# Sending the first attention maxima in two parts, and other banks for half of the value projections

## The diff under test

The maxima of the first three query tiles of the first pair (all that pass one reads, as 322 columns lie within 384) are gathered by an operation of their own (`c_mp`), turned (`c_rp`), and sent as `row_part`: the row of the first map by the SP queue, that of the second by ScalarE's queue. `row_in` of the first pair then carries the other tiles and the halo. Two products of the next pair, not five, stand ahead of pass one (`LED`), and the other eight are placed inside it. The value projections of the second half of the tokens take banks 0 and 1, and wait for `c_rp` in place of `c_row`. The fillers after most of the first maxima and the four ahead of the first scores go, others stay; loads of small parameters move up.

```diff
-LED = 5
+LED = 2
...
-            op("pe", "c_val", nb, i, after=[("dve", "c_x", nb, k) for k in range(2)] + [("pool", "w_lo", ("v",))] + [("pe", "c_row", 0)] * nb, takes=[("c_val", nb, i)])
+            op("pe", "c_val", nb, i, after=[("dve", "c_x", nb, k) for k in range(2)] + [("pool", "w_lo", ("v",))] + [("pe", "c_rp")] * nb, takes=[("c_later" if nb else "c_val", nb, i)])
...
-    for qt in range(OWN):
-        for h in range(2):
-            if not early_max(qt, h):
-                busy(("max", qt, h), 3, [("pe", "c_two", 0, qt, h)])
-    busy("rows", 4, [("pe", "c_row", 0)] + [("pe", "c_val", 1, i) for i in range(4)])
+    for qt in range(3):
+        busy(("max", qt), 3, [("pe", "c_two", 0, qt, 1)])
...
+        if m == 0:
+            op("dve", "c_mp", after=[("dve", "c_two", 0, qt, h) for qt in range(3) for h in range(2)] + [("pool", "c_fill")], took=0.15)
+            op("pe", "c_rp", after=[("dve", "c_mp")], takes=[("c_rp", 0)], took=0.12)
+            op("act", "c_rp", after=[("pe", "c_rp")], frees=[("c_rp", 0)], took=0.26)
...
+        if m in SPLIT:
+            op(part_by(m), "row_part", m, after=[("act", "c_rp"), ("dma", "c_stack", m)], land=(f"rowpart{m}", 1), lasts=2.4, took=0.75)
...
-        here = [("dma", kind, m) for kind in ("row_in", "c_stack") for m in two] + [("dma", "c_early", m) for m in two if m in SPLIT] + [("dma", "c_one", MAPS[two[0]][0])]
+        here = [("dma", "c_stack", m) for m in two] + [("dma", "row_in", m) if t else (part_by(m), "row_part", m) for m in two] + [("dma", "c_early", m) for m in two if m in SPLIT] + [("dma", "c_one", MAPS[two[0]][0])]
...
-    P.arrange({None: [[b] for b in range(8)], "c_val": [[4], [5], [6], [7], [0]], "c_s": duos, "c_two": [[2, 3]], "c_a": [[2]], "c_b": [[3]], "c_twofirst": [[2, 3], *duos], "busy": [[1]], **{k: [[b] for b in range(8) if b != 1] for k in ("c_rot",)}, **{k: [[0], [1]] for k in ("c_pv", "c_ft", "c_row")}})
+    P.arrange({None: [[b] for b in range(8)], "c_val": [[4], [5], [6], [7], [0]], "c_s": duos, "c_two": [[2, 3]], "c_a": [[2]], "c_b": [[3]], "c_twofirst": [[2, 3], *duos], "c_twonext": [[2, 3], [6, 7]], "busy": [[1]], **{k: [[b] for b in range(8) if b != 1] for k in ("c_rot",)}, **{k: [[0], [1]] for k in ("c_pv", "c_ft", "c_row", "c_rp", "c_later")}})
...
     if pair == 1:
-        return [("pre", -1)] * LED + [("post", 0), ("pre", 1), ("mid", 1), ("post", 2), ("pre", 3), ("mid", 3)][0:10 - LED]
+        return [("pre", -1)] * LED + [("post", 0), ("mid", 0), ("pre", 1), ("mid", 1), ("pre", 2), ("mid", 2), ("pre", 3), ("post", 3)]
...
+def part_by(m):
+
+    return "act" if m else "dma"
...
-    return "c_twofirst" if m == 0 or m == 2 and 2 * qt + h < LED else "c_two"
+    if m == 0 and (qt < 3 or not h and qt < 4):
+        return "c_twofirst"
+    return "c_twonext" if m == 0 else "c_two"
...
+            def row_part(m):
+                n, sh = MAPS[m]
+                r, s = p0_of(sh) + 48, sems[P.value["act", "row_part", (m,)][0]]
+                w.wait_ge(*act("c_rp"))
+                w.wait_ge(*dma("c_stack", m))
+                to = raw32(c_qst[n][r:r + 1, sh // 2, 0:384]).rearrange("o (q n) -> o q n", q=3)
+                e.dma_start(to, raw32(c_mr[0])[6:9]).then_inc(s, 16)
...
+            def c_mp():
+                w.wait_ge(*pool("c_fill"))
+                for h in range(2):
+                    for qt in range(3):
+                        w.wait_ge(*dve("c_two", 0, qt, h))
+                e.tensor_reduce(c_mm[:, 0, :, 0:3], c_mx[:, 0, :, 0:3], AX.X, ALU.max, negate=True).then_inc(VE, 1)
...
-                e.dma_start(to[:, 0:128 * OWN].rearrange("o (q n) -> o q n", q=OWN), rows[0:OWN]).then_inc(s, 16)
+                qs = 3 if m in SPLIT else 0
+                e.dma_start(to[:, 128 * qs:128 * OWN].rearrange("o (q n) -> o q n", q=OWN - qs), rows[qs:OWN]).then_inc(s, 16)
```

## What the kernel has to compute

```python
q = rope_rotate((x @ Wq.T).reshape(b, s, 2 * H, D))      # H = 8 heads, two maps each, D = 16
k = rope_rotate((x @ Wk.T).reshape(b, s, 2 * H, D))
v = (x @ Wv.T).reshape(b, s, H, 2 * D)
def sdpa(q, k, v):
    scores = jnp.einsum('bshd,bthd->bhst', q, k) * d ** (-0.25)
    w = jax.nn.softmax(scores, axis=-1)
    return jnp.einsum('bhst,bthd->bshd', w, v)
o = sdpa(q1, k1, v) - lam * sdpa(q2, k2, v)
o = norm(o) * ln_w + ln_b
return o.reshape(b, s, e) @ Wo.T
```

## Baseline

| | before |
|---|---|
| median of three runs | 581.02 us |
| profiled execution, its own time | 582.79 us |
| its span (slowest of 8 cores; all cores 575.7 to 581.0) | 581.0 us |
| TensorE busy | 537.5 us, 93% |
| VectorE busy | 402.1 us, 69% |
| ScalarE busy | 308.9 us, 53% |
| TensorE's share of the chain that ended last | 71% |
| VectorE's share of that chain | 13% |

### One profiled run, no edit

How to read it: one execution, slowest core, us unless ns; L and a number is a source line. 1 busy time by engine, 2 the same in 40 slices (tenths; PEclk the granted TensorE clock), 3 DMA queues, 4 the chain that set the end, 5 groups by cost and what they waited for, 6 DMA issues and landing times.

```text
span 581.0 us, 10834 instructions; the slowest of 8 cores (575.7 to 581.0 us)
## 1 busy us (share of the span) xinstructions
PE 537.5 (93%) x4094; PEld 394.6 (68%) x4094; DVE 402.1 (69%) x925; ACT 308.9 (53%) x655; POOL 242.6 (42%) x305
## 2 busy tenths in 40 slices
PE   3999989999999999999999999999979987999894
PEld 2767778888844444444444478778879965888894
DVE  2677984156896887778873289897666586865754
ACT  3413243321705677676777614688746457876531
POOL 2568556332602321317536158643343494402211
PEclk9989999999999999999999999999989997999997
DMA  7321023000231220111121010001122300000001
GB/s 180 85 90 30 20 73 101 1 1 17 51 105 51 89 64 22 46 46 43 56 75 38 0 47 0 2 5 61 29 79 62 77 26 1 2 11 11 6 10 36
DMA packets 19903, 25.39 MB, mean 44 GB/s; under 512 B 5498, under 2 KB 13868, under 8 KB 19852
## 3 DMA queue, kind: packets, MB, share of 16 engines
q1 hardware_dynamic: 19852, 24.71, 14.8%
HBM read 17.67 MB, written 0.66 MB: 32 GB/s over the span
## 4 chain that ended last, share of the span: by engine, by line
PE 71%; DVE 13%; ACT 4%; POOL 4%; DMA 4%; issue 2%; SPq 1%; POOLq 0%; DVEq 0%; ACTq 0%
PE pw L195 18%; PE ps L1318 10%; PE ps L195 6%; PE pw L986 5%; PE pw L1251 4%; PE pw L1295 4%; PE ps L986 3%; PE pw L1494 3%; PE pw L1441 3%; DVE c_mx L1915 3%; PE pw L1185 2%; PE pw L1401 2%; DMA x<-in_L_attn_x 2%; PE ps L1401 1%; ACT c_p L1599 1%
## 5 line engine op out<-in xcount | busy, mean ns | idle before, releaser
L1599 ACT ACTIVATE c_p<-pw 128x644 f32<-128x644 f32 x128 | 83.4, 705 | 26.1 <-PE pw L1295 26.1
L1318 PE MATMUL ps<-c_p,c_v 128*64 128x322 f32 x512 | 86.8, 450 | 0.0
L1915 DVE TENSOR_REDUCE c_mx<-pw 128x2 f32<-128x1024 f32 x47 | 56.5, 1220 | 7.0 <-PE pw L1251 6.2
L1318 PEld LDWEIGHTS ps<-c_p,c_v 128*64 128x64 f32 x512 | 29.7, 135 | 30.7 <-issue 17.4
L195 PE MATMUL pw<-wqkv,d_xb 128*128 128x512 f32 x162 | 43.8, 414 | 0.0
L1251 PE MATMUL pw<-c_kst,c_qst 48*128 48x512 f32 x160 | 36.8, 466 | 4.0 <-DVE c_mx L1915 1.8
L1669 ACT ACTIVATE d_sm<-d_sm,d_mx 128x256 f32<-128x256 f32 x80 | 39.6, 502 | 1.1 <-DVE d_mx L2072 1.0
L2297 POOL TENSOR_TENSOR d_ss<-d_ss,half 128x16 f32<-128x16 f32 (+1 forms) x11 | 33.4, 3038 | 8.8 <-DVE d_rp L2079 5.2
L2184 POOL TENSOR_SCALAR stat<-stat 128x1 f32<-128x1 f32 (+1 forms) x31 | 7.1, 229 | 69.2 <-DVE stat L1788 65.9
L1295 PE MATMUL pw<-c_qst,c_kst 49*128 49x322 f32 x256 | 34.3, 344 | 0.8 <-ACT c_p L1599 0.8
L195 PEld LDWEIGHTS pw<-wqkv,d_xb 128*128 128x128 f32 x162 | 30.0, 194 | 7.3 <-issue 0.5
(11 more groups left out here) (345 smaller groups left out, 1379.9 us busy)
## 6 DMA issues: line engine op xcount, KB each, us to landing
staging<-in_L_ffn_wqkv SPq DMA_DIRECT2D x12, 256.0 KB
c_kst<-k_parts SPq DMA_DIRECT2D x14, 192.0 KB
staging<-in_L_ffn_w SPq DMA_DIRECT2D x10, 248.0 KB
c_qst<-q_parts SPq DMA_DIRECT2D x14, 120.8 KB
xpos<-in_c_xpos SPq DMA_DIRECT2D x2, 768.0 KB, 8.5
staging<-in_L_ffn_w SPq DMA_DIRECT2D x10, 124.0 KB
x<-in_L_attn_x SPq DMA_DIRECT2D x2, 512.0 KB, 7.8
staging<-in_L_ffn_wo SPq DMA_DIRECT2D x4, 256.0 KB
```

The lines of the kernel that those rows point to most:

```text
L1318: ins = e.matmul(pv[64 * k:64 * k + 64, 0:NH], c_v[:, kt, 33 * hd:33 * hd + 64], p[:, NH * k:NH * k + NH], start=kt == 0, stop=kt == 7, sk ...
L1599: e.activation(c_p[q % 4].rearrange("p (i n) -> p i n", i=2), pw[b0 // 2 - 1][:, :].rearrange("p (i n) -> p i n", i=2)[:, :, 0:NH], ACT.Ex ...
L1915: e.tensor_reduce(c_mx[:, m // 2 % 2, :, qt, h], both, AX.X, ALU.max).then_inc(VE, 1)
```

## Expected

VectorE was taken to set the pace: first score 5.3 us earlier, pass one about 12.5 us against 9.04, so pass two some 2.1 us earlier and 581.0 - 2.1 = 578.9 us; range 576.5 to 581.6.

## On the chip

The kernel now needs 0.93% more time.

The changed kernel takes 586.0 us (median; 585.27 to 588.09, 5 runs) where the kernel before takes 581.02 us: a ratio of 1.0093 with a 95% interval of 1.0064 to 1.0121. It is 5.0 us slower.

The account below looks back on a forecast made before the run.

Parts of the forecast that it names:

- slower by over 0.5%: Whole kernel: the outcome of a time more than 0.5% above the kernel before, given a chance of 0.14.
- The row of maxima leaves after seven of them: Ahead of pass one: the part that pass one reads is sent at 167.1 us in place of 172.7.
- ScalarE's DMA queue, the extra copy and the 0.17 us reduction: Ahead of pass one: second DMA queue, extra row copy and reduction (forecast as 0.15 us) are off the path.
- The first score near 174 us: Start of pass one: the first score follows two maxima products of the next pair, 5.3 us earlier than before.
- Pass one grows from 9.04 to about 12.5 us: Pass one: eight next-pair products inside share one bank pair and cost about 10 + 4 x 0.59 = 12.5 us.
- From pass two on TensorE's work is the same: Pass two onward: unchanged TensorE work, so the end moves with pass two's start, some 2.1 us earlier.
- TensorE's clock was taken for constant: Whole sum: the forecast has no term for a change of TensorE's clock.
- The way to the other side: Pass one: eight products each wait 0.5 + 1.23 + 0.59 us; it takes 18.6 us, the kernel 585 us.

## Looking back

### Why the prediction was wrong

The prediction was 578.9 us, 2.1 us faster; the kernel takes 586.0 us, an outcome (slower by over 0.5%) that had been given a chance of 0.14. Its steps, one by one:

- The row of maxima leaves after seven of them, 5.6 us earlier: right. They are written out after the seventh reduction, on the mean of the cores at 164.6 us in place of 170.7. ScalarE's DMA queue, the extra copy and the 0.17 us reduction, put at nothing, cost little: 0.52 us of TensorE ahead of the third value projection, whose bank ScalarE frees late behind its DMA; the first score follows the last projection directly.
- The first score near 174 us, since two products of the next pair (for its maxima) come ahead of it: wrong in the kernel's favour. The slowest core has the score at 171.10 and the first of these products at 171.50; nothing in the plan ties the score behind them, because the function that gives the places returns early for those ahead of pass one and records no order. The passes start at 170.6 us in place of 177.25, 6.7 us earlier.
- Pass one grows from 9.04 to about 12.5 us, as eight such products in it wait for the one bank pair: the mechanism is right. With only the placement put into the kernel before, seven of them fell into pass one, and it lasted 11.7 us on two cores that kept the full clock. In the changed kernel nine do, as the two that were to lead follow the first score, and with the clock held by 16 fillers (products that nobody reads, put into TensorE's idle places) it lasts 13.7 us. (Added up, 174 and 12.5 put pass two at 186.5 us, 1.8 us earlier than before and not 2.1; the miss does not hang on that.)
- From pass two on TensorE's work is the same, so the end moves with pass two's start: wrong. Pass two lasts 11.2 us before, 13.3 with the clock held and 15.4 as changed. One more product for maxima, the pair's last, now falls into its beginning, and the halo's product and the last value products stand behind it: from the first score to the halo's product it is 1.15 us on the slowest core of before and 3.02 us on that with the clock held.
- TensorE's clock was taken for constant; the sum has no term for it. This is the step that failed for the sign. The waits were summed up as lost time only; but TensorE, which on the slowest core stood idle 1.72 of the four us from 172 to 176, 1.32 of them in one piece, was then granted half its clock up to about 196 us, and four value products took 1.34 us in place of 0.76.

The main cause of the 5.0 us is this half clock. Sixteen fillers in the idle places, with everything else in place, held the clock at 1.00 on all eight cores, shortened the 16 passes of the attention from 160.8 to 155.9 us and brought the kernel to 581.86 us, 1.0018 (0.9999 to 1.0038) of the time before. Without the half clock the change would be worth nothing either: the 6.7 us won at the start go to 6.8 us more in passes one and two. Of those, five products more inside the passes are about 2 us of TensorE's time (some 0.4 us each, from one start to the next operation's); the remaining 4.8 us are put down by difference to waits for the bank pair, partly filled by the fillers, and for the order behind it; no run shows them apart.

That the placement (eight products of the next pair inside the passes, not five) opens gaps without the rest of the change is shown in part. Put alone into the kernel before, it cost a ratio of 1.018, with passes of 157.7 to 159.5 us on four cores, and the clock fell to 0.50 on each: on two in pass one, on the other two only in pass two, at gaps of 1.12 and 1.30 us around the halo's product, which that run puts ahead of the pair's last product and the changed kernel behind it. Undone in the changed kernel, it left 584.59 us: the clock then fell on every core within 1.7 us of the first score, where four fillers of the kernel before had been taken out and TensorE waited 1.85 us; with nine fillers there the passes shortened from 154.0 to 151.5 us. The way to the other side that the prediction named, 585 us by a full wait of 2.3 us at each of eight products, comes near the time by luck: at full clock a product that stays whole follows the last after 1.82 us and pass one lasts 13.7, not 18.6 us.

The Trainium skill, "TensorE: Matmul & The Clock Gate", section "A second HAM failure mode: psum-queue depth-cycling", tells of a kernel in which "the PE micro-idles between MM groups frequently enough that HAM oscillates" while it cycles through PSUM banks (HAM is its name for what sets the clock). The trace here agrees: on the slowest core the gaps ahead of the next pair's products are 0.39 to 1.32 us, ended by VectorE's maxima, which free the bank pair, and the clock goes from 1.00 to 0.50 and back, on four of the eight cores twice.

Open is what value banks, second queue and moved loads cost or give each by themselves; none was run alone. With all of them in, the placement undone and the clock held by nine fillers, the kernel is still at 1.0044 (1.0022 to 1.0067). Its trace shows a row of maxima that waits behind six parameter loads on the SP queue, with 1.38 to 2.50 us of idle TensorE on every core; in the changed kernel four go ahead and no core waits there, so that run does not price the change without its placement. Open too is what it is about the fillers that holds the clock, the idle time that they fill or the kind of product that they are (128*128 in the profile, where those for maxima are 48*128 and the scores 49*128).

### What to carry to other kernels

When a change lets TensorE start earlier into a stretch that another engine paces, sum up its idle time there as well as its work: short waits that cost little by themselves can halve the clock of what follows them (here for 3.4 to 24 us at a time), and a few products nobody reads, put only where it must wait anyway, tell in one run whether they did. Size such fillers by what the neighbour waits for: 27 of them held the clock, but took back about half of what 16 gain in the passes (158.2 and 155.9 us, against 160.8 without any). And a bank pair shared by all products of a kind sets a period, here 1.82 us for a whole maximum; moving more of them into a stretch buys an earlier start with the same time later. The Trainium skill, "Perfetto Trace Analysis", section "Optimization Strategy", says that "the same gap repeating for a stretch of the kernel", on the engine that should be saturated, can mean too little room in SBUF or PSUM for the next tile. The trace here agrees in that VectorE stands idle 0.60 us ahead of one maximum after another while the next product waits for the one bank pair; no run gave these products a second pair.

### What the runs showed of the hardware

The clock did not come back as soon as TensorE was busy again. On the slowest core it was busy 7.61 of the 8.00 us from 176 to 184 at the half clock, and stayed at 0.50 until 196.4 us. In the same execution core 1 got its full clock back at about 181 us, lost it at about 187 and had it again at about 194. The eight cores run the same program, but their spells at half clock lasted between 3.4 and 24 us, and the passes between 159.0 and 162.5 us; with the clock held they agreed within 0.8 us.
